# Attention values projected without zero padding, and a reciprocal that writes the widened columns

## The diff under test

TensorE projects the main values with 64 columns for each half in place of 256. `vmain` is zeroed once at the start, and VectorE adds the bias in two operations, one for each half of the partitions, that write only the 8 columns of each head. VectorE's reciprocal reads the 16 sums, each broadcast 8 times, and writes the 128 columns of `rexp`; ScalarE's copy and the tile `rsum` are gone.

```diff
 def project_v(u, slot):
     for e in range(2):
         rows = slice(KMAIN * e, KMAIN * e + KMAIN)
-        last = pe.matmul(ps[rows, bank_v, 0:HALF * STRIP], ctxT[:, slot, KREM:KREM + KMAIN], wv_st[:, e, :], start=True, stop=True)
+        last = pe.matmul(ps[rows, bank_v, 0:VCOLS], ctxT[:, slot, KREM:KREM + KMAIN], wv_main[:, e, :], start=True, stop=True)
...
 # ScalarE
                 if batch(t):
-                    after(act, rsum_ready, t - 1)
+                    after(act, rexp_ready, t - 1)
                     after(act, w_ready, t - 1)
                     exponentials(0)
-                if batch(t - 1):
-                    act.wait_ge(rsum_ready, t)
-                    after(act, ct_done, t + 3)
-                    act.copy(rexp[:], rsum[:, q, :, None].broadcast_to([P, H, DH])).then_inc(rexp_ready, 1)
                 first_group(t)
...
 # VectorE
+            dve.memset(vmain[:], 0.0).then_inc(zeroed, 1)
...
-                    after(dve, rexp_ready, t - 2)
-                    dve.reciprocal(rsum[:, q, :], sums[:, q, :]).then_inc(rsum_ready, 1)
+                    after(dve, ct_done, t + 3)
+                    dve.reciprocal(rexp[:], sums[:, q, :, None].broadcast_to([P, H, DH])).then_inc(rexp_ready, 1)
...
-                    dve.tensor_tensor(vmain[:, q, :], ps[:, bank_v, 0:HALF * STRIP], bv_st[:], ALU.add).then_inc(vmain_ready, 1)
+                    if isinstance(t, int) and t == 1:
+                        dve.wait_ge(zeroed, 2)
+                    spots = lambda v: v.rearrange("p (g h d) -> p g h d", h=2, d=DH)
+                    for e in range(2):
+                        rows = slice(KMAIN * e, KMAIN * e + KMAIN)
+                        v = dve.tensor_tensor(free_dims(vmain[rows, q, DH * e:DH * e + 1], (2 * STRIP, HALF // 2), (STRIP + 2 * DH, 2), (1, DH)),
+                                              spots(ps[rows, bank_v, 0:VCOLS]), spots(bv_main[rows, :]), ALU.add)
+                    v.then_inc(vmain_ready, 1)
```

More of the change, by code:

```diff
@@ L70 @@
 W0_COLS = 3 * P + 4 + 4
-W1_COLS = 4 * HALF * STRIP // 2 + HALF * STRIP + 5 * P
+VCOLS = HALF * DH
+W1_COLS = 3 * VCOLS + 5 * P
 def build(nc, x, ctx_in, fside, mask, w0_in, w1_in, eyes_in, late_w, keys, values, fsideT, out, gates_dram):
@@ L96, in build @@
         bias_q, bias_k, gates_in, headmask = (w0[:, 3 * P + f:3 * P + l] for f, l in ((0, 1), (1, 2), (2, 4), (4, 8)))
-        wv_st = w1[:, 0:2 * HALF * STRIP].rearrange("p (e c) -> p e c", e=2)
-        bv_st = w1[:, 2 * HALF * STRIP:3 * HALF * STRIP]
-        wv_sb, wo_sb, remmask, bv_rows, bo_rows = (w1[:, 3 * HALF * STRIP + k * P:3 * HALF * STRIP + (k + 1) * P] for k in range(5))
+        wv_main = w1[:, 0:2 * VCOLS].rearrange("p (e c) -> p e c", e=2)
+        bv_main = w1[:, 2 * VCOLS:3 * VCOLS]
+        wv_sb, wo_sb, remmask, bv_rows, bo_rows = (w1[:, 3 * VCOLS + k * P:3 * VCOLS + (k + 1) * P] for k in range(5))
         eyes = sb("eyes", [P, 4 * (KMAIN + KREM)], F16)
@@ L148, in build @@
         negmax, sums = sb("negmax", [P, 2, H]), sb("sums", [P, 2, H])
-        rsum = sb("rsum", [P, 2, H])
         wmain, wrem = sb("wmain", [P, HALF // 2, P]), sb("wrem", [P, 2, P])
@@ L186, in build @@
         shifted, exp_done = sem("shifted"), sems("exp_done", 2)
-        sumb_ready, rsum_ready, rexp_ready, w_ready = sem("sumb_ready"), sem("rsum_ready"), sem("rexp_ready"), sem("w_ready")
+        sumb_ready, rexp_ready, w_ready = sem("sumb_ready"), sem("rexp_ready"), sem("w_ready")
         d_done, d_copied, p_done, p_copied = sem("d_done"), sem("d_copied"), sem("p_done"), sem("p_copied")
@@ L1407 @@
     wv_heads, bv_heads = (inputs[n].reshape(-1, H, DH) for n in ("L0_xattn_wv_k", "L0_xattn_wv_b"))
-    wv_strips = np.zeros((D, 2, HALF, 4, DH), np.float32)
-    bv_strips = np.zeros((2, HALF, 4, DH), np.float32)
-    for m in range(HALF):
-        for e in range(2):
-            wv_strips[:, e, m, 2 * (m % 2) + e] = wv_heads[:, 2 * m + e]
-            bv_strips[e, m, 2 * (m % 2) + e] = bv_heads[0, 2 * m + e]
+    wv_even_odd = np.concatenate([wv_heads[:, e::2].reshape(D, VCOLS) for e in range(2)], axis=1)
+    bv_even_odd = np.concatenate([np.tile(bv_heads[:, e::2].reshape(1, VCOLS), (KMAIN, 1)) for e in range(2)])
     headmask, remmask, restart, eyes = shape_constants()
@@ L1418 @@
                   column("L0_xattn_wk_b"), rows("g_xattn"), rows("g_ffn"), headmask]
-    attn_cols = [wv_strips.reshape(D, 2 * HALF * STRIP), np.repeat(bv_strips.reshape(2, HALF * STRIP), KMAIN, axis=0),
+    attn_cols = [wv_even_odd, bv_even_odd,
                  inputs["L0_xattn_wv_k"], inputs["L0_xattn_wo_k"], remmask, rows("L0_xattn_wv_b"), rows("L0_xattn_wo_b")]
```

## The program it belongs to

```python
q = _split_heads(query @ wq_k + wq_b, H)        # H = 16, dh = 8
k = _split_heads(key_in @ wk_k + wk_b, H)
v = _split_heads(value @ wv_k + wv_b, H)
logits = jnp.einsum('bhqd,bhkd->bhqk', q, k) / jnp.sqrt(dh)
logits = logits + neg[:, None, :, :]
attn = jax.nn.softmax(logits, axis=-1)
attn = attn * group_prob[:, None, :, :]
out = jnp.einsum('bhqk,bhkd->bhqd', attn, v)
return out @ wo_k + wo_b
...
x = x + jnp.tanh(g_xattn[0]) * attention(_layernorm(x), ctx_1024)
x = x + jnp.tanh(g_ffn[0]) * experts(_layernorm(x))
```

## Where the time went without the edit

| | before |
|---|---|
| median of 3 runs | 736.98 us |
| the profiled execution, its span | 737.05 us, 735.1 us |
| busy: PE / DVE / ACT / POOL | 697.7 / 601.9 / 541.3 / 586.8 us |
| DVE busy, 200 to 250 us | 46.66 of 50 us |
| PE busy, 200 to 250 us | 50.00 of 50 us |
| ACT busy, 200 to 250 us | 50.00 of 50 us |

### Its profile

How to read it: one execution, slowest core, us unless ns; L and a number is a source line. 1 busy time by engine, 2 the same in 40 slices (tenths; PEclk the granted TensorE clock), 3 DMA queues, 4 the chain that set the end, 5 groups by cost and what they waited for, 6 DMA issues and landing times.

```text
span 735.1 us, 22079 instructions
## 1 busy us (share of the span) xinstructions
PE 697.7 (95%) x5988; PEld 427.8 (58%) x5988; DVE 601.9 (82%) x1547; ACT 541.3 (74%) x1931; POOL 586.8 (80%) x873
## 2 busy tenths in 40 slices
PE   5898999998999999999889998999999999999997
PEld 4666777776677777667544443444444444444443
DVE  7899999998899988999778897776777766777753
ACT  5698999999899999999745545555655555655553
POOL 3568988889988878887568877888888888888885
PEclk9899999999999999999999999999999999999999
DMA  9422222222222222222557878988889987889973
GB/s 348 152 63 56 70 61 71 65 66 58 66 67 67 66 64 68 58 61 68 144 117 173 185 176 200 225 198 197 193 205 214 231 206 183 199 201 212 238 190 92
DMA packets 69696, 102.37 MB, mean 139 GB/s; under 512 B 16896, under 2 KB 52096, under 8 KB 69120
## 3 DMA queue, kind: packets, MB, share of 16 engines
q1 hardware_dynamic: 68624, 96.99, 54.2%
q10 hardware_dynamic: 1008, 4.59, 1.5%
HBM read 96.31 MB, written 5.24 MB: 138 GB/s over the span
## 4 chain that ended last, share of the span: by engine, by line
PE 62%; ACT 15%; DVE 11%; issue 6%; POOL 2%; DMA 2%; ACTq 0%; POOLq 0%; DVEq 0%; SPq 0%
ACT soft L671 9%; PE ps L570 7%; PE ps L572 7%; PE ps L571 7%; PE ps L586 7%; PE ps L588 7%; PE ps L587 7%; PE ps L454 3%; PE ps L377 2%; PE ps L433 2%; ACT xn L684 2%; PE ps L410 2%; DMA mask_in<-in_mask 2%; PE ps L423 2%; PE ps L389 2%
## 5 line engine op out<-in xcount | busy, mean ns | idle before, releaser
L1284 POOL TENSOR_TENSOR hid_lo<-hid,hid_hi 128x512 f16<-128x512 f32 x256 | 293.1, 1161 | 63.1 <-ACT hid_hi L770 50.5
L770 ACT CAST hid_hi<-hid 128x512 f16<-128x512 f32 x256 | 156.9, 618 | 155.7 <-DVE hid L1108 155.6
L1108 DVE SCALAR_TENSOR_TENSOR hid<-ps,gates_wide 128x512 f32<-128x512 f32 x256 | 175.9, 688 | 92.9 <-PE ps L572 66.7
L671 ACT ACTIVATE soft<-ps,negmax 128x77 f32<-128x77 f32 x512 | 171.8, 425 | 17.2 <-DVE negmax L950 17.1
L671 ACT ACTIVATION_READ_ACCUMULATOR soft<-ps,negmax 128x1 f32 x512 | 143.3, 304 | 0.0
L1233 POOL TENSOR_TENSOR wmain<-soft,prob_g 128x512 f32<-128x512 f32 x64 | 76.1, 1190 | 47.4 <-ACT soft L671 46.9
L570 PE MATMUL ps<-x_hi,keys_hi 128*128 128x512 f16 x256 | 97.0, 379 | 0.9 <-DVE x_all L962 0.9
L586 PE MATMUL ps<-hid_hi,values_hi 128*128 128x512 f16 x256 | 97.0, 379 | 0.7 <-ACT hid_hi L770 0.4
L588 PE MATMUL ps<-hid_lo,values_hi 128*128 128x512 f16 x256 | 97.0, 379 | 0.0
L587 PE MATMUL ps<-hid_hi,values_lo 128*128 128x512 f16 x256 | 97.0, 379 | 0.0
L572 PE MATMUL ps<-x_hi,keys_lo 128*128 128x512 f16 x256 | 97.0, 379 | 0.0
(11 more groups left out here) (175 smaller groups left out, 1534.5 us busy)
## 6 DMA issues: line engine op xcount, KB each, us to landing
gates_wide<-gates_dram SPq DMA_DIRECT2D x256, 256.0 KB, 7.4
mask_in<-in_mask SPq DMA_DIRECT2D x64, 128.0 KB, 2.1
ctxT<-in_ctx SPq DMA_DIRECT2D x64, 102.5 KB, 2.0
probT<-in_fsideT SPq DMA_DIRECT2D x64, 64.0 KB, 2.0
out<-keys_raw SPq DMA_DIRECT2D x16, 256.0 KB, 7.9
prob_g<-in_fside SPq DMA_DIRECT2D x64, 38.5 KB, 1.8
x_all<-in_x SPq DMA_DIRECT2D x1, 1280.0 KB, 16.5
keys_raw<-in_keys ACTq DMA_DIRECT2D x1, 1024.0 KB, 10.8
```

What stands on the lines that cost most here:

```text
L671: v = act.activation(soft[:, p, h * KEYS:(h + 1) * KEYS], ps[:, bank_lg[r], (h - 4 * r) * KEYS:(h - 4 * r + 1) * KEYS], ACT.Exp, bias=negm ...
L770: act.copy(hid_hi[:, f % RING, :], hid[:, f % LAG, :]).then_inc(hhi_ready, 1)
L1108: dve.scalar_tensor_tensor(hid[:, f % LAG, :], ps[:, bank_u[f % UP], :], 0.0, gates_wide[:, f, :], ALU.max, ALU.mult).then_inc(hid_ready, 1)
L1284: pool.tensor_tensor(hid_lo[:, f % RING, :], hid[:, f % LAG, :], hid_hi[:, f % RING, :], ALU.subtract).then_inc(hlo_ready, 1)
```

## Timing with the edit

Run time went up by 3.6%.

The kernel takes 763.99 us (762.59 to 765.69, 4 runs) against 736.86 us before in the same runs (4 runs). The ratio is 1.0361, with a 95% interval of 1.0344 to 1.0378: 27.1 us slower. The profiled execution has a span of 763.9 us against 735.1 us.

A forecast was written before the change was run, and what follows sets the result against it. TensorE was taken to set the attention's pace, VectorE close behind. The step, 5.16 - 0.18 + 0.71 = 5.69 us, is 0.53 us more; over 64 steps 737 + 34 = 771 us, with 757 to 783 us holding it 8 times in 10.

The forecast's parts named there:

- VectorE gets 0.71 us more in every step.: VectorE's reciprocal in each attention step: 953 ns for 128 columns against 0.24 us for 16, broadcast input or not.
- TensorE sets the pace: Attention half: the chain of waits stays on TensorE, line 410 coming round after 5.16 us, with VectorE close behind.
- both gains stay off the path, because of the reciprocal.: Attention step: TensorE's shorter projection (0.58 to an estimated 0.2 us) and ScalarE's dropped copy were to bring no time.
- The two scattered adds I take as even with the single wide one.: VectorE's bias add to the values: two scattered adds were to cost as much as the one wide add, no difference.
- TensorE's earlier logits can give back only 0.18 us, so the new step is 5.69 us.: VectorE's wait for TensorE ahead of line 950: only its 0.18 us comes off, giving 5.16 - 0.18 + 0.71 us.
- The loop from the shift through ScalarE's exponential to the sums: Closed loop through VectorE: shift, ScalarE's exponential (0.81 us), line 942, maxima, reciprocal, masked product, shift; the reciprocal lies on it.
- Steps with statistics have nothing to give back and pay about 0.7 us.: Attention steps where VectorE also does norm statistics or gates: no wait to give back, about 0.7 us more each.
- steps which already waited longer pay less: Attention steps where VectorE already waited longer: they were to pay less for the reciprocal; no size given.
- The sum, 0.53 us in each of 64 steps, 34 us.: All attention steps: 5.69 us in place of 5.16, 34 us in all, with the feed-forward half unchanged.
- The route to a faster kernel: Reciprocal hidden in VectorE's waits, loop not closed; TensorE's 0.38 us in 64 steps brings 24 us, 713 us; chance of faster 0.05.

## Review

### Why the prediction was right, and where its terms were off

The main cause of the 27.1 us: VectorE's reciprocal of 128 columns lasts 0.94 us where the one of 16 lasts 0.24, it comes in each of the 64 attention steps, and VectorE had little room in them. With this reciprocal alone, put into the kernel before, the time was 761.25 us. With the new values alone (64 columns projected, two scattered adds, but 16 columns inverted and ScalarE's copy kept) it was 738.19 us against 737.34 us. With the whole change, but 16 columns inverted and then widened by a multiply on the same engine, it was 744.07 us. Below, a statistics step is one in which VectorE also does two norm statistics (16 in a row are measured), a plain step one without them (11 in a row).

- **"VectorE gets 0.71 us more in every step."** Right. It was read from the only reciprocal of 128 columns from SBUF to SBUF in the profile before (953 ns), against 0.24 us for 16. Start to start the difference is 0.70 us. By columns it is (942 - 243) / 112 = 6.2 ns for each further result. A product of 512 columns holds VectorE 0.59 us and one of 128 columns 0.20 us, (0.59 - 0.20) / 384 = 1.0 ns a column. A broadcast input saved nothing: 16 sums, each read 8 times, took 942 ns, about as much as the 128 different numbers of the other one, 953 ns.

  The Trainium skill, "Vector Engine (DVE) Microarchitecture Reference", section 5.2 (Rate slope and fixed cost), has 1.0417 ns a column for the built-in operations of one or two sources, and the trace agrees for the products. The reciprocal's 6.2 ns are six times that. The same page, section 3.2 (Anatomy of a single slice), describes it as a start step and an iterated divide that take the whole pipeline.

- **"TensorE sets the pace", and "both gains stay off the path, because of the reciprocal."** The outcome is right, the reason only half. TensorE's saving is real: the projection of the values (line 410) held it 0.58 us and holds it 0.27 now (255.88 to 256.15 in the timeline after). But even with the narrow reciprocal, with the new values alone, it bought nothing: a plain step went from 5.16 to 5.15 us. Three engines were full or nearly so before the change: from 105 to 165 us TensorE and ScalarE were busy for 60.00 of 60 us and VectorE for 59.51. ScalarE stood right behind TensorE, which the prediction didn't count. Only when nothing widened the reciprocals at all did the time fall, by 5.4 us, to what ScalarE allowed in the plain steps (4.97 us) and VectorE in the statistics steps (5.18 us).

- **"The two scattered adds I take as even with the single wide one."** Wrong. They go through half the columns (64 twice against 256) and hold VectorE for 0.48 us against 0.33. Each lasts 0.20 to 0.23 us. That is what 64 columns less than the 128 of a product with a record of 0.28 us should last by the 1.0 ns above, so an estimate puts nothing on the scattering itself. But neither the second add nor what follows starts before its forerunner has ended, while all around them an instruction starts some 0.08 us before the end of the one in front (258.75 + 0.29 is 259.04, and the next started at 258.96). The adds begin in partitions 0 and 64. In the statistics steps this costs 0.16 us (5.72 us with the wide reciprocal alone, 5.88 with both). In plain steps it cost 0.01, as VectorE had 0.14 us there in which it waited for ScalarE.

  The Trainium skill, "VectorE: DVE Perf Modes", section "Two Vector instructions with no wait between them", has a rule for this: an instruction whose input or output starts in another group of 32 partitions than the last one read from or written to the same memory is held until all earlier ones have finished. The starts here agree with it, for the second add and for the one behind it. No run here moves the adds to the same partitions.

- **"TensorE's earlier logits can give back only 0.18 us, so the new step is 5.69 us."** The loop from the shift through ScalarE's exponential to the sums exists, but what it gives back was mis-sized: the plain step with the wide reciprocal alone is 5.49 us. It gave back 0.37 us, 5.16 + 0.70 - 5.49. Two things were missed in the reading. The sums (line 942) hold VectorE 0.70 us though their record lasts 0.80, so the wait behind them was 0.28 us, not the printed 0.18. And the sums start 1.64 us behind the start of the shift in place of 1.73. The record of the exponential between them is 0.72 us long there and 0.81 before. In the whole change the loop sets nothing: VectorE has no gap in a plain step, and its own instructions fill the 5.50 us.

- **"Steps with statistics have nothing to give back and pay about 0.7 us."** The size is right, 5.15 to 5.88 us, but by luck. The reciprocal alone takes such a step to 5.72 us, as 0.12 us of waiting were given back there; the scattered adds, set at nothing, bring the other 0.16. That steps which already waited longer pay less is right: six steps in the middle paid nothing (34.6 to 34.3 us).

- **The sum, 0.53 us in each of 64 steps, 34 us.** The distances between reciprocals show 26.8 us. Most of what is missing lies in the last 19 of them, which paid 4.7 us where 0.53 us each would be 10.1 (before the change they already took 5.69 us each), and in the six steps that paid nothing. The plain steps paid 0.34 us each. The statistics steps and the first 11 paid more than 0.53, so errors in part cancel in the sum. The time came out 7 us below the likeliest value, inside the range.

- **The route to a faster kernel**, 713 us by 0.38 us of TensorE in each step (it was 0.31), did not exist: even with the cost on VectorE removed and nothing widened, the kernel stayed at 732.22 us.

### What to carry to other kernels

Before an operation is moved from one engine to another "for free", look at what it costs per result, not per instruction: a reciprocal over broadcast columns took as long as one over different ones, and 16 divisions with a cheap widening behind them took 0.36 us a step less than 128. Fusing two instructions helps only if the slower rate is not spread over the larger output.

Where several engines are full, taking work from one shows nothing until the others are lighter too; add up start-to-start distances for each engine in one step before counting on the saving. Two operations on halves of a tile in different partitions can cost more than one operation over twice the columns.

### What was not expected of the hardware

- Two adds of 64 partitions by 64 columns hold VectorE longer (0.48 us) than one of 128 by 256 (0.33 us), as told above; neither of the two places where the starting partition changes has the usual overlap.
- A record's duration on ScalarE is not the work. The long exponential was recorded with a mean of 0.89 us from 150 to 250 us with the new values alone, 0.80 us before and 0.72 us after, and the 128x77 one with 0.53, 0.45 and 0.38, while the starts of the short ones stayed 0.30 us apart. A full ScalarE alone doesn't make them long: with nothing widened it starts without a gap too (plain steps of 4.97 us), and the records from 210 to 250 us were 0.73 and 0.39 us, against 1.07 and 0.72 us with the new values alone. What sets their length stays open.
- TensorE's projection, with a quarter of the columns, fell only from 0.58 to 0.27 us.
